# Cosine and last layer's turn loops rearranged, and a pair's products summed on VectorE

### What is the reference?

```python
def _L1_gnn_ref(x, adj, beta):
    norm2 = jnp.linalg.norm(x, axis=1, keepdims=True)
    cos = beta[0] * (x @ x.T) / (norm2 @ norm2.T + 1e-07)
    masked = cos + (1.0 - adj) * -1000000000.0
    P = jax.nn.softmax(masked, axis=1)
    return P @ x

def _L3_gnn_ref(x, adj, kernels, att_kernels):
    conv = jnp.einsum('nd,hdf->hnf', x, kernels)
    a_self = jnp.einsum('hnf,hf->hn', conv, att_kernels[:, :F])
    a_neigh = jnp.einsum('hnf,hf->hn', conv, att_kernels[:, F:])
    scores = jax.nn.elu(a_self[:, :, None] + a_neigh[:, None, :], alpha=1.0)
    mask = jnp.exp(adj * NEG_BIG) * NEG_BIG
    p = jax.nn.softmax(scores + mask[None, :, :], axis=-1)
    out = jnp.einsum('hnm,hmf->hnf', p, conv)
    return out.transpose(1, 0, 2).reshape(N, H * F)

h = jnp.maximum(_layernorm(x, axis=-1), 0.0)
x = x + _L1_gnn_ref(h, adj, L1_gnn_beta)
```

### What does the change do?

In the cosine layer VectorE sums a pair's 2 x 128 products in one reduction and multiplies the sums by their scales, and ScalarE makes both weights in one activation. The turns stand beside steps 22 to 83, with the weights and the accumulation one step later, and the second turn of a step is lifted behind the step's mask. The far rows are scattered without the layer's input, straight from the sums; the input's far rows are loaded in one DMA and added to all 20 tiles in one operation after the layer. In the last layer 72 turns stand in the steps instead of 80, and the load of a turn's tile number into a register moves from the turn's start to the step before it.

```diff
-TURNS = 80
+TURNS = 72
+FIRST1 = 22
+LAST1 = 84
...
         def beside1(g):
-            return [s for s in range(TURNS1) if FIRST_STEP + s * (TURN_STEPS - FIRST_STEP) // TURNS1 == g]
+            return [s for s in range(TURNS1) if FIRST1 + s * (LAST1 - FIRST1) // TURNS1 == g]
...
-            for u in range(TAIL):
-                sp.wait_ge(sem(f"row_out{u}"), 16 * len(range(u, FAR, TAIL)))
+            sp.wait_ge(sem("per_row1"), FAR // 5)
+            sp.dma_start(x1_far, x1_dram.rearrange("(i q) f -> q i f", q=P)[:, HEAD:T, :]).then_inc(sem("xr_in"), 16)
+            sp.wait_ge(sem("far_put"), 16 * FAR)
...
-            pool.wait_ge(sem("per_row1"), 1)
-            for i in range(FAR + 2):
-                if i < FAR:
-                    if i >= TAIL:
-                        pool.wait_ge(sem(f"row_out{i % TAIL}"), 16 * (i // TAIL))
-                    fetch(landed1[:, i % TAIL, 0:F], x1_dram, row_ids[:, i:i + 1], f"x_row{i % TAIL}")
-                if i >= 2:
-                    pool.wait_ge(sem("x_row_done"), i - 1)
-                    pool.indirect_dma_start(attended, bass.IndirectOffsetOnAxis(row_ids[:, i - 2:i - 1].bitcast(U32), 0),
-                                            landed1[:, (i - 2) % TAIL, 0:F], None
-                                            ).then_inc(sem(f"row_out{(i - 2) % TAIL}"), 16)
+            for i in range(FAR):
+                pool.wait_ge(sem("per_row1"), i // 5 + 1)
+                pool.indirect_dma_start(attended, bass.IndirectOffsetOnAxis(row_ids[:, i:i + 1].bitcast(U32), 0),
+                                        sum1[:, i, 1:F + 1], None).then_inc(sem("far_put"), 16)
...
-            def dots2(s, r):
-                act.wait_ge(sem("lift1"), s * 2 + 1)
-                for k in range(2):
-                    nc.scalar.activation(product[:, k, 0:F], product[:, k, 0:F], ACT.Copy, accum_out=dot2[:, r, k:k + 1]
-                                         ).then_inc(sem("dot2"), 1)
-
             def weights2(s, r):
-                act.wait_ge(sem("lift1"), s * 2 + 2)
-                act.wait_ge(sem("dot2"), s * 2 + 2)
-                for k in range(2):
-                    nc.scalar.activation(weight2[:, r, k:k + 1], dot2[:, r, k:k + 1], ACT.Exp, bias=nbeta,
-                                         scale=scale2[:, r, k:k + 1]).then_inc(sem("weight2"), 1)
+                act.wait_ge(sem("gauge1"), s + 1)
+                nc.scalar.activation(weight2[:, r, :], scale2[:, r, :], ACT.Exp, bias=nbeta).then_inc(sem("weight2"), 1)
...
             for g in range(STEPS):
+                exponents(g, g % 4)
+                for s in beside1(g - 1)[1:]:
+                    weights2(s, s % 4)
                 if g + 2 < STEPS:
                     norms_of(g + 2)
-                for s in beside1(g):
-                    dots2(s, s % 2)
-                exponents(g, g % 4)
-                for s in beside1(g):
-                    weights2(s, s % 2)
+                for s in beside1(g)[:1]:
+                    weights2(s, s % 4)
...
                 nc.vector.scalar_tensor_tensor(scale2[:, r, :], product[:, :, F], 1.0, landed1[:, first:first + 2, F + 2],
                                                ALU.add, ALU.mult).then_inc(sem("lift1"), 1)
+                nc.vector.tensor_reduce(dot2[:, r, :], product[:, :, 0:F], AX_X, ALU.add).then_inc(sem("dot2"), 2)
+
+            def gauge1(s, r):
+                dve.wait_ge(sem("dot2"), s * 2 + 2)
+                dve.wait_ge(sem("lift1"), s * 2 + 2)
+                nc.vector.tensor_tensor(scale2[:, r, :], scale2[:, r, :], dot2[:, r, :], ALU.mult
+                                        ).then_inc(sem("gauge1"), 1)
...
-                nc.vector.memset(zero_col, 0.0).then_inc(sem("per_row1"), 1)
-
-            def leave_row1(i):
-
-                u = i % TAIL
-                dve.wait_ge(sem(f"x_row{u}"), i // TAIL * 16 + 16)
-                nc.vector.scalar_tensor_tensor(landed1[:, u, 0:F], sum1[:, i, 1:F + 1], per_row1[:, i:i + 1],
-                                               landed1[:, u, 0:F], ALU.mult, ALU.add).then_inc(sem("x_row_done"), 1)
+                for i in range(0, FAR, 5):
+                    rows = sum1[:, i:i + 5, 1:F + 1]
+                    nc.vector.tensor_tensor(rows, rows, per_row1[:, i:i + 5].unsqueeze(2).to_broadcast([P, 5, F]), ALU.mult
+                                            ).then_inc(sem("per_row1"), 1)
 
             tiles = {}
             cosines(0, 0)
             for g in range(STEPS):
-                if g == FIRST_STEP:
+                if g == FIRST1:
                     unit_own()
-                for s in beside1(g):
-                    if s not in tiles:
+                    for s in beside1(g):
                         tiles[s] = tile_of(s)
-                    lift(s, s % 2, 2 * s % LAND, f"landed{s % (LAND // 2)}", s // (LAND // 2) + 1, tiles[s])
+                for s in beside1(g)[:1]:
+                    lift(s, s % 4, 2 * s % LAND, f"landed{s % (LAND // 2)}", s // (LAND // 2) + 1, tiles[s])
+                for s in beside1(g - 1)[1:]:
+                    gauge1(s, s % 4)
                 if g + 1 < STEPS:
                     cosines(g + 1, (g + 1) % 4)
                 masked(g, g % 4, adj_u8[:, g % T:g % T + 1, g // T * NB:(g // T + 1) * NB])
-                for s in beside1(g + 1):
-                    tiles[s] = tile_of(s)
-                for s in beside1(g):
-                    gain1(s, s % 2, 2 * s % LAND, tiles[s])
+                if g >= FIRST1:
+                    for s in beside1(g + 1):
+                        tiles[s] = tile_of(s)
+                for s in beside1(g)[1:]:
+                    lift(s, s % 4, 2 * s % LAND, f"landed{s % (LAND // 2)}", s // (LAND // 2) + 1, tiles[s])
+                for s in beside1(g)[:1]:
+                    gauge1(s, s % 4)
+                for s in beside1(g - 1):
+                    gain1(s, s % 4, 2 * s % LAND, tiles.pop(s))
                 if g % T == 3 and g > T:
                     finish1(g // T - 1, (g // T - 1) % 2)
-                if g == TURN_STEPS:
+                if g == LAST1:
                     late_turns1()
-                if TURN_STEPS < g <= TURN_STEPS + FAR:
-                    leave_row1(g - TURN_STEPS - 1)
...
-            dve.wait_ge(sem("xr_in"), 48)
+            dve.wait_ge(sem("xr_in"), 64)
+            c.up(nc.vector.tensor_tensor(xr[:, HEAD:T, :], xr[:, HEAD:T, :], x1_far, ALU.add))
             moments(dve, c, xr, range(T))
...
-            def reach_out(s, r, first, landing, rounds):
-
-                i = dve.value_load(turn_tile[:, bass.ds(s, 1)], min_val=0, max_val=FAR)
+            def reach_out(s, r, first, landing, rounds, i):
...
                 masked3(g, g % RING, adj8[:, g % T:g % T + 1, g // T * NB:(g // T + 1) * NB])
+                for s in beside(g + 1):
+                    tiles[s] = tile_of(s)
                 for s in beside(g):
-                    gain(s, s % 4, 2 * s % LAND, tiles[s])
+                    gain(s, s % 4, 2 * s % LAND, tiles.pop(s))
```

More of the change, by code:

```diff
@@ L201, in build @@
         product = view(15028, 2 * (F + 1) * 4, F32).rearrange("p (k c) -> p k c", c=F + 1)
[L202 to L205, removed]
+        dot2 = view(16064, 32, F32).rearrange("p (r k) -> p r k", k=2)
+        scale2 = view(16096, 32, F32).rearrange("p (r k) -> p r k", k=2)
+        weight2 = view(16128, 32, F32).rearrange("p (r k) -> p r k", k=2)
+        per_row1 = view(16160, FAR * 4, F32)
+        x1_far = view(53632, FAR * 512, F32).rearrange("p (i f) -> p i f", f=F)
         work = view(65792, 8192, F32).rearrange("p (b c) -> p b c", c=NB)
@@ L453, in _ @@
                 for u in range(TAIL):
-                    sp.wait_ge(sem(f"row_out{u}"), 32 * len(range(u, FAR, TAIL)))
+                    sp.wait_ge(sem(f"row_out{u}"), 16 * len(range(u, FAR, TAIL)))
                 with sp.Fori(BLOCKS, blocks) as j:
@@ L734, in _ @@
                     if i >= TAIL:
-                        pool.wait_ge(sem(f"row_out{i % TAIL}"), 16 * (i // TAIL) + 16 * len(range(i % TAIL, FAR, TAIL)))
+                        pool.wait_ge(sem(f"row_out{i % TAIL}"), 16 * (i // TAIL))
                     pool.indirect_dma_start(landed[:, i % TAIL, 0:F], None, x2_dram,
@@ L739, in _ @@
                 if i >= 2:
-                    pool.wait_ge(sem("x_row_done"), FAR + i - 1)
+                    pool.wait_ge(sem("x_row_done"), i - 1)
                     pool.indirect_dma_start(out, bass.IndirectOffsetOnAxis(row_ids[:, i - 2:i - 1].bitcast(U32), 0),
@@ L744, in _ @@
             for u in range(TAIL):
-                pool.wait_ge(sem(f"row_out{u}"), 32 * len(range(u, FAR, TAIL)))
+                pool.wait_ge(sem(f"row_out{u}"), 16 * len(range(u, FAR, TAIL)))
         @block.scalar
@@ L863, in _ @@
                         with act.Fori(TURNS1, turns) as s:
-                            dots2(s, 0)
                             weights2(s, 0)
@@ L1519, in masked, with finish1 @@
```

(28 more changed lines are left out.)

### What does the profiler show before the change?

One profiled execution on the slowest core, in us unless ns is written; L12 is line 12 of the kernel. 1 busy time (PEld: TensorE's weight loads), 2 busy tenths in 40 slices (PEclk: granted clock), 3 DMA queues, 4 the chain that ended last, 5 costly groups with the idle time before them and its releaser, 6 DMA issues.

```text
span 2135.4 us, 32333 instructions
## 1 busy us (share of the span) xinstructions
PE 1348.2 (63%) x8485; PEld 868.0 (41%) x8485; DVE 1476.5 (69%) x3616; ACT 710.2 (33%) x1423; POOL 841.0 (39%) x945
## 2 busy tenths in 40 slices
PE   4899950166666664013656657548998757666777
PEld 3566630155555554013434435335556741111111
DVE  5899981499998998226576667483227337888898
ACT  4666500000000000002466776330002016666666
POOL 0000005266657666730555555400001026555545
PEclk9899975555555555555888898859998778888799
DMA  3999720221111111241322212300000231112211
GB/s 120 313 323 323 259 45 11 58 43 43 43 36 49 42 43 43 51 67 40 87 35 59 42 40 46 84 0 1 1 1 17 71 20 14 41 41 50 41 42 43
DMA packets 127899, 145.65 MB, mean 68 GB/s; under 512 B 25666, under 2 KB 110947, under 8 KB 127401
## 3 DMA queue, kind: packets, MB, share of 16 engines
q1 hardware_dynamic: 100816, 91.77, 14.3%
q0 software_dynamic: 26976, 52.58, 11.7%
HBM read 126.60 MB, written 17.66 MB: 68 GB/s over the span
## 4 chain that ended last, share of the span: by engine, by line
PE 25%; DVE 24%; issue 23%; DVEq 9%; POOL 7%; ACT 5%; DMA 5%; SPq 0%; POOLq 0%; ACTq 0%
PE ps L973 8%; PE ps L562 8%; DVE arena L1793 3%; DVEq L1423 3%; PE ps L1124 3%; PE ps L988 3%; DVE arena L1751 2%; DVE arena L1745 2%; ACT arena L835 2%; POOL arena L643 2%; ACT arena L829 2%; DVE arena L1557 2%; DVE ps L1415 2%; DVE arena L1544 1%; POOL sorted_lists L600 1%
## 5 line engine op out<-in xcount | busy, mean ns | idle before, releaser
L1028 PE MATMUL ps<-ident_bf,arena 128*128 128x128 bf16 x2272 | 268.0, 312 | 201.9 <-DVE small L1415 167.9
L622 POOL DMA_INDIRECT arena<-v_table,index_now x320 | 304.3, 951 | 157.8 <-DVE arena L1426 90.2
L1028 PEld LDWEIGHTS ps<-ident_bf,arena 128*128 128x128 bf16 x2272 | 230.8, 146 | 239.3 <-DVE small L1415 204.8
L1149 PE MATMUL ps<-arena 128*65 128x512 f32 x384 | 224.1, 714 | 48.8 <-DVE arena L1751 48.8
L705 POOL DMA_INDIRECT arena<-head_rows,arena x160 | 154.0, 963 | 195.1 <-DVE arena L1793 83.1
L973 PE MATMUL ps<-arena,adj 128*128 128x385 bf16 x1024 | 212.4, 331 | 9.8 <-DVEq L1206 9.8
L1070 PE MATMUL ps<-arena 128*128 128x129 f32 x768 | 125.2, 313 | 120.2 <-DVE arena L1519 120.2
L643 POOL DMA_INDIRECT arena<-unit_rows,arena x144 | 139.2, 967 | 149.3 <-DVE arena L1557 77.5
L1070 PEld LDWEIGHTS ps<-arena 128*128 128x128 f32 x768 | 109.0, 217 | 195.4 <-DVE arena L1519 177.3
L1247 DVE MAX8 arena<-ps 128x8 f32<-128x512 f32 x256 | 176.5, 690 | 10.3 <-PE ps L988 7.2
L1415 DVE CUSTOM_DVE_ANT_0 ps<-arena,ps,small 128x2048 f32<-128x2048 f32 x71 | 167.2, 2355 | 16.4 <-issue 14.2
(11 more groups left out here) (267 smaller groups left out, 2260.7 us busy)
## 6 DMA issues: line engine op xcount, KB each, us to landing
arena<-adj_t SPq DMA_DIRECT2D x128, 512.0 KB, 5.3
arena<-v_table,index_now POOLq DMA_INDIRECT x320, 2.5
x_rows<-arena SPq DMA_DIRECT2D x2, 2048.0 KB, 11.4
arena<-head_rows,arena POOLq DMA_INDIRECT x160, 2.6
arena<-unit_rows,arena POOLq DMA_INDIRECT x144, 2.6
head_rows<-arena SPq DMA_DIRECT2D x1, 2112.0 KB, 6.7
unit_rows<-arena SPq DMA_DIRECT2D x1, 2096.0 KB, 7.2
v_table<-arena POOLq DMA_DIRECT2D x32, 64.0 KB, 4.7
```

The costliest lines, as they stand in the source:

```text
L622: pool.indirect_dma_start(gathered[:, s % SLOTS, :], None, table, bass.IndirectOffsetOnAxis(index_now[:, s:s + 1].bitcast(U32), 0)).then_i ...
L1028: ins = nc.tensor.matmul(ps[:, 4 * half + t // 4, (t % 4) * P:(t % 4 + 1) * P], column[:, tt:tt + 1].to_broadcast([P, P]), ident_bf[:], st ...
L1149: ins = nc.tensor.matmul(ps[0:FH + 1, 4 + b * 2 + h, :], cp[:, t, h, :], work3[w][:, h, :], start=(t == 0), stop=(t == T - 1))
```

### How fast was the old version?

| what | value |
|---|---|
| median of 3 runs | 2131.01 us (2130.83 to 2136.07) |
| profiled execution, its span | 2137.09 us, 2135.4 us |
| busy: VectorE, TensorE, ScalarE, GpSimd | 1476.5, 1348.2, 710.2, 841.0 us |
| 1100 to 1250 us (cosine layer, turns): VectorE, ScalarE, GpSimd busy of 150 us | 105.26, 104.88, 87.27 us |
| 1800 to 2000 us (last layer): VectorE, ScalarE, GpSimd busy of 200 us | 173.38, 123.37, 115.12 us |
| VectorE's two passes over 128x512 in a cosine step (L1514, L1519) | 683 and 693 ns |
| VectorE's accumulation in the cosine layer (L1557), two a turn | 356 ns |
| VectorE's accumulation in the last layer (L1793), four a turn | 281 ns |

### Faster or slower?

The kernel now needs 3.9% less time.

The changed kernel takes 2049.63 us (median of 4 runs, 2048.43 to 2052.32) against 2132.8 us for the kernel before, measured beside it (4 runs): a ratio of 0.961, 95% interval 0.9593 to 0.9628, or 83 us less. It was forecast at 2062 us, 2032 to 2096.

What follows compares the result with a forecast made beforehand. The prediction took a VectorE-ScalarE ring to bound the cosine layer's turns and VectorE the last layer. From 2131 us it took 31 (12 + 30 + 11 - 19 - 3) and 38 (19 and 19): 2062 us, range 2032 to 2096.

Steps and rivals of the forecast that it cites:

- Taking the sums off ScalarE opens the ring: Cosine layer: one VectorE reduction with a small multiply replaces ScalarE's two sums; the ring opens but VectorE becomes the limit.
- A step takes 3.2 us, so the turns gain only about 12 us: Cosine layer's one-turn steps: VectorE carries 3.26 us, about 3.2 with overlap, against 3.37; 72 turns gain about 12 us.
- Some 31 us remain behind the turns: Cosine layer's end: scatters alone, about 1.3 us each, beside eleven plain steps leave some 31 us, 30 saved.
- Ten plain steps ahead of the turns cost 19 us, the vanished wait gives 11: Cosine layer, turns from step 22: own rows landed saves 11 us; ten plain steps of 1.9 us ahead cost 19.
- Eight empty turns, about 2.3 us each, 19 us: Last layer: eight of 80 turns are empty, each costing about 2.3 us with its register load; 19 us saved.
- About two thirds of 28.6 us disappear, 19 us: Last layer: the register load moves under a running pass, where about two thirds of 28.6 us disappear; 19 us saved.
- The strongest way to the other side: Both layers VectorE-limited: reduction, multiply and waits cost 1.4 us a turn, 72 turns lose 101 us, 2163 us; slower 0.04.

### Why was the prediction right in its sum, and where its steps went wrong?

The kernel was forecast at 2062 us and took 2049.63, within the stated range. Two layers gave about the same: the cosine layer 43.0 us (forecast 31), the last layer 43.3 us (forecast 38). In the cosine layer most of the missing 12 us are in the turns, which gained 21.3 us and not 12, and in the stretch ahead of them. In the last layer one term was too high and one too low, and 3.4 us ahead of the turns were in no term.

**The main cause.** In the old cosine layer a dense step with one turn beside it (the weighing of two neighbour rows for each of 128 far rows) took 3.37 us because VectorE and ScalarE waited for each other in a ring: ScalarE's two sums of a turn's products, which need VectorE's product, stood ahead of the exponent for which VectorE's mask waited. The mask's rows, groups by line from 820 to 1500 us, before and after, show 49.1 us of waiting for the exponent, and 0.6:

```profile
L1519 DVE TENSOR_TENSOR arena<-arena,adj 128x512 f32<-128x512 f32 x96 | 66.5, 693 | 49.2 <-ACT arena L829 49.1
```

```profile
L1506 DVE TENSOR_TENSOR arena<-arena,adj 128x512 f32<-128x512 f32 x96 | 65.7, 685 | 0.6 <-ACT arena L826 0.6
```

With both halves of the turn's rearrangement undone in the changed kernel (the sums on ScalarE again, ahead of the exponent, and a turn begun and ended in one step) that wait is back (39.1 us among the turns), the turns take 239.3 us instead of 217.6, and the kernel 22 us more by ratio. Behind the turns, fetching, adding and scattering 20 row tiles one by one cost 19 us, and leaving the turns at steps 12 to 71 cost 18 us. In the last layer the exposed register load cost 22 us and the eight empty turns 14 us. Each number is of a run in which that alone was put back, and is known to some 5 us. They add up to 95 us, more than the 83 gained, so they are not independent: the scatters alone and the later place alone each leave the same stretch behind the turns long.

**"Taking the sums off ScalarE opens the ring": the cause was named too narrowly.** It does open it, but so does the order alone. With the sums left on ScalarE, behind the exponent, and the accumulation one step later, the kernel took 2035.86 us, 15 us less than the changed one. With the sums on VectorE and the old order it took 2046.72 us, no more than the changed kernel (12 us less by ratio, 6.5 by the layer's trace). VectorE's reduction is thus no gain beside the new order: it puts 0.41 us a turn on the engine that is then the limit, and a one-turn step takes 2.84 us instead of 2.51. Which part of the order opens the ring, the exponent ahead of the sums or the later accumulation, was not run by itself.

**"A step takes 3.2 us, so the turns gain only about 12 us": the term was too high.** It added durations (3.26 us). Most operations on VectorE start 0.07 to 0.08 us before the record of the one ahead of them ends, and the eight of a step make 2.84 us. The turns gained 21.3 us, although two more steps stood among them and 19.7 us of waiting for landings were new, which the prediction left out. With the sums on VectorE and the old order that wait was 1.3 us at 2.92 us a step, so most of it goes with the order, in which a turn holds its landing buffers a step longer; that the buffers are the reason is argued, not shown.

**"Some 31 us remain behind the turns": right.** 33.3 us remain of 62.5, 29.2 saved where 30 were forecast. The prediction put this down to the scatters, with eleven plain steps beside them; the runs show that both the scatters without the layer's input and the later place are needed. Either one undone leaves 57.7 or 53.8 us there.

**"Ten plain steps ahead of the turns cost 19 us, the vanished wait gives 11": both terms right, and a gain beside them left out.** Ten steps of 1.86 us are 18.6 us, and the wait for the far tiles' own rows fell from 11.2 us to nothing; yet the stretch to the first turn grew by 4.7 us, not 8. Two of the other 3 us lie in the layer's first four steps, without a turn: ScalarE now makes a step's exponent ahead of a later step's denominators, and the mask of step 2 no longer waits 1.79 us for it. The rest lies in the last step ahead of the turns. In the two runs with ScalarE's old order the stretch took 49.9 and 50.4 us, 8.0 and 8.5 more than before the change, as forecast.

**"Eight empty turns, about 2.3 us each, 19 us": near in size, by another sum.** Four products of 0.28, two operations of 0.17 and a register load (28.6 us of idle time over 80 turns, 0.36 each) add up to 1.8 us and not 2.3, or 15 us. With 80 turns put back the trace has 2.2 us a turn, but without an exposed load, for that is hidden by then: some 1.4 us of work, and 5.2 us of more waiting for landings in all. The runs have 14 us. That the term came out near its size is in part luck.

**"About two thirds of 28.6 us disappear, 19 us": low.** All of it disappears. With the load put back 23.9 us of idle time return for 72 turns, and a plain one-turn step takes 3.76 us instead of 3.32: more than its share of the idle time, since the operation behind the load no longer overlaps the one ahead of it. Over the turn steps 23.9 us remain of that, because 8.4 us of waiting for landings go.

**The strongest way to the other side**, 1.4 us more on VectorE per turn with nothing regained, did not come: reduction and multiply take 0.56 us a turn, and the mask's wait for ScalarE is gone. Its 2163 us were the forecast plus 101 us and so still held the 12 us that the turns were to gain; with nothing regained it should have been 2175.

### What carries over to other kernels?

When two engines wait for each other in every step, try first to reorder what each does (the value that the partner waits for goes first) before work is moved to the engine that will then be the limit; here the order with the sums left in place was 15 us quicker than order and move together. The new order, with its accumulation a step later, also holds the landing buffers a step longer, which may be why rows were waited for 19.7 us here against 1.3 in the old order. A register load in front of an operation is worth hiding under a long pass: 72 of them made the turn steps 23.9 us longer.

### What did the runs show of the hardware that was not expected?

GpSimd's indirect fetches became slower in the last layer, 963 ns on average before and 1249 ns after, though nothing in them was changed. The timeline of the changed kernel, VectorE's passes and GpSimd's fetches:

```profile
1885.68 1.21 DVE L1746 SCALAR_TENSOR_TENSOR arena<-arena,ps 128x1024 f32<-128x1024 f32 x1
...
1885.90 0.95 POOL L702 DMA_INDIRECT arena<-head_rows,arena  x1 [0.30 <-DVE arena L1792]
...
1886.88 1.22 DVE L1752 SCALAR_TENSOR_TENSOR arena<-arena,adj 128x1024 f32<-128x1024 f32 x1
1887.15 1.77 POOL L702 DMA_INDIRECT arena<-head_rows,arena  x1 [0.30 <-issue]
```

A fetch that starts during the pass with one input in PSUM takes 0.95 us; one that starts during the mask, whose two inputs both lie in SBUF, takes 1.77 us. Of the 136 fetches from 1740 to 1980 us, 55 start during a mask and take 1.74 us on average; the 81 others take 0.94. In the kernel before, 10 of 152 start during a mask. The kernel with the register load put back shifts the fetches too: 4 of 136 start during a mask there, and the mean over all its fetches is 950 ns. The other way round, in the kernel before, a fetch started 0.12 us ahead of a mask:

```profile
1880.58 0.94 POOL L705 DMA_INDIRECT arena<-head_rows,arena  x1 [0.30 <-issue]
1880.70 1.21 DVE L1751 SCALAR_TENSOR_TENSOR arena<-arena,adj 128x1024 f32<-128x1024 f32 x1
```

The fetch took 0.94 us and the mask 1.21, its usual length. The Trainium skill, "SBUF — State Buffer", section "Who interferes with whom", says that a VectorE instruction with two SBUF inputs contends with a GpSimd instruction that reads SBUF, and that the order of issue decides which of the two blocks. The trace agrees for the fetch that starts second (1.77 instead of 0.95 us), and not for the mask that starts second, which was not lengthened. What this costs here is small at most: in the last layer VectorE waited 8.4 us for landings in all. No run took the contention away by itself.
